# A 1-core transformer kernel: the opening of its attention shares transfers between two queues and puts one gated row's sum into the loop, and its scan rows take their steps in another order

## What was changed

In the scan stage, PE projects the values before the time steps, and DVE takes them in that order. DVE's scan of the values (`CS`) stands behind `XC` instead of before it. ACT normalises the next row (`normalise_new`), and PE turns it, in the body before the one that convolves it, so that `scaled_copy` is done there too. The logits are made ahead of `mp`, `grown` stands later, and `guess` stands ahead of `EDT`. The statistics on POOL have two operations fewer, and no gather is put between them.

In attention's opening, `store_high(1)`, half of the first step's key loads, all stores of the second half of the heads and `load_scoret(0)` are issued by ACT; SP keeps the rest. Row 0 of attention is turned in another bank (`xt0`), ahead of row 1's value projection, and DVE takes `z_low(0)` ahead of `add_gated0(1)`. The third gated row's value projection and sum are put into the loop's steps 0 and 1. The longer blocks that only moved are cut.

```diff
--- before.py
+++ after.py
+            def finish(eng, run, turn):
                 h, (rows, first, wide) = turn % 2, spans(turn)
                 eng.wait_ge(stats_done, counted(turn))
                 ch = Chain(eng, link_sem, turn * LINKS)
                 st = [ST[:, h, rows, k] for k in range(6)]
                 total, mean, less, var, a0, a1 = (v[:, h, rows] for v in (SUM, MEAN, LESS, VAR, A0, A1))
-                ve, half, root, sq = (v[:, h, wide] for v in (VE, HALF, ROOT, SQ))
+                ve, root, sq = (v[:, h, wide] for v in (VE, ROOT, SQ))
                 run.tensor_tensor(a0, st[2], st[5], ALU.add)
                 run.tensor_tensor(total, st[1], st[4], ALU.add)
                 ch.link(run.tensor_tensor(a1, st[1], st[4], ALU.subtract))
                 run.tensor_scalar(less, total, -0.5, None, ALU.mult)
-                run.tensor_scalar(a0, a0, 1.0 / D, None, ALU.mult)
-                ch.link(run.tensor_scalar(a1, a1, 0.5, None, ALU.mult))
+                run.tensor_scalar(a0, a0, 4.0 / D, None, ALU.mult)
                 ch.link(run.tensor_tensor(a1, a1, a1, ALU.mult))
                 ch.link(run.tensor_tensor(var, a1, a0, ALU.add))
                 if turn < B:
-                    run.tensor_scalar(VE[:, h, NEW], VAR[:, h, NEW], 1.0 + EPS_RMS, EPS_RMS * EPS_LN, ALU.mult, ALU.add)
-                ch.link(run.tensor_scalar(VE[:, h, first], var, EPS_LN, None, ALU.add))
+                    run.tensor_scalar(VE[:, h, NEW], VAR[:, h, NEW], 0.25 * (1.0 + EPS_RMS), EPS_RMS * EPS_LN, ALU.mult,
+                                      ALU.add)
+                ch.link(run.tensor_scalar(VE[:, h, first], var, 0.25, EPS_LN, ALU.mult, ALU.add))
                 eng.sem_inc(ve_ready, 1)
-                run.tensor_scalar(half, ve, -0.5, None, ALU.mult)
-                if meanwhile is not None:
-                    meanwhile()
                 eng.wait_ge(guessed, turn + 1)
                 ch.link(run.tensor_tensor(sq, root, root, ALU.mult))
-                ch.link(run.tensor_tensor(sq, sq, half, ALU.mult))
-                ch.link(run.tensor_scalar(sq, sq, 1.5, None, ALU.add))
+                ch.link(run.tensor_tensor(sq, sq, ve, ALU.mult))
+                ch.link(run.tensor_scalar(sq, sq, -0.5, 1.5, ALU.mult, ALU.add))
                 ch.link(run.tensor_tensor(root, sq, root, ALU.mult))
                 if turn < B:
                     run.tensor_tensor(MR[:, h, NEW], LESS[:, h, NEW], ROOT[:, h, NEW], ALU.mult)
...
@@ -791,7 +788,7 @@
                 by_chunk = lambda v: v.rearrange("p (c n) -> p c n", n=CHUNK)
                 spread = lambda v: v.unsqueeze(2).broadcast_to([P, CHUNKS, CHUNK])
                 NEWCHUNK = CT[:, CONST["newchunk"]]
-                PDT, PV, PVS, PG = range(4)
+                PV, PVS, PDT, PG = range(4)
 
                 with nc.Block() as block:
                     @block.sync
...
                                 cb.link(nc.vector.tensor_tensor(TV[:], E1[:], VIN[:], ALU.mult))
-                                cb.link(nc.vector.tensor_tensor_scan(out=CS[:], data0=NEWCHUNK, data1=TV[:],
-                                                                     initial=0.0, op0=ALU.mult, op1=ALU.add))
                             if a is not None:
                                 dve.wait_ge(conv_sig, a + 1)
                                 some_wait(dve, proj_done, 4 * (a - 1))
                                 nc.vector.scalar_tensor_tensor(out=XC[:, ah, :], in0=cv[:], scalar=CONV_B, in1=SC[:],
                                                                op0=ALU.add, op1=ALU.mult).then_inc(xc_ready, 1)
                             if b is not None:
+                                cb.link(nc.vector.tensor_tensor_scan(out=CS[:], data0=NEWCHUNK, data1=TV[:],
+                                                                     initial=0.0, op0=ALU.mult, op1=ALU.add))
                                 cb.link(nc.vector.tensor_tensor(BOUT[:], by_chunk(CS[:])[:, :, CHUNK - 1],
                                                                 by_chunk(E2[:])[:, :, CHUNK - 1], ALU.mult))
                                 dve.wait_ge(small_exp, b + 1)
...
@@ -883,12 +880,12 @@
                                 assert cb.n == NB, cb.n
                             if a is not None:
                                 ca = Chain(dve, chain_a, a * NA)
-                                dve.wait_ge(dt_exp, a + 1)
-                                nc.vector.tensor_scalar(EDT1[:], EDT[:], 1e4, 1.0, ALU.min, ALU.add).then_inc(dt_low, 1)
                                 dve.wait_ge(proj_done, 4 * a + PVS + 1)
                                 ca.link(nc.vector.tensor_tensor(ROTS[:], pvv[:], TURN, ALU.mult))
                                 nc.vector.sem_inc(turned_v, 1)
                                 ca.link(nc.vector.tensor_tensor(ROT[:], ROTS[:, 0, :], ROTS[:, 1, :], ALU.add))
+                                dve.wait_ge(dt_exp, a + 1)
+                                nc.vector.tensor_scalar(EDT1[:], EDT[:], 1e4, 1.0, ALU.min, ALU.add).then_inc(dt_low, 1)
                                 assert ca.n == NA, ca.n
                             if b is not None:
                                 dve.wait_ge(mixed, b + 1)
...
 
+                        def normalise_new(r, tiles):
+                            act.wait_ge(ln.ready, r + 1)
+                            some_wait(act, turned, r - 1)
+                            for u in tiles:
+                                nc.scalar.activation(XN[:, r % 2, u, :], X[:, r * TPB + u, :], ACT.Identity,
+                                                     scale=ln.rstd(r, RMS, u),
+                                                     bias=ln.minus(r, RMS, u)).then_inc(xn_ready, 1)
+
+                        def scaled_copy(r):
+                            act.wait_ge(turned, r + 1)
+                            some_wait(act, conv_done, r - 1)
+                            nc.scalar.activation(CV[:, r % 2, KC - 1:], tp[:], ACT.Identity,
+                                                 scale=NORM_SCALE).then_inc(scaled, 1)
+
+                        def grown(r, tiles):
+                            act.wait_ge(xn_ready, r * TPB + TPB)
+                            act.wait_ge(r1_ready, r + 1)
+                            for u in tiles:
+                                nc.scalar.activation(X[:, r * TPB + u, :], X[:, r * TPB + u, :], ACT.Identity,
+                                                     scale=R1P[:, r % 2, u:u + 1],
+                                                     bias=ln.minus(r, LN, u)).then_inc(x_plus, 1)
+
                         def body(b, h, a, c):
-                            ah = 1 - h
                             d = b - 2 if b is not None and b >= 2 else None
-                            if a is not None:
-                                act.wait_ge(ln.ready, a + 1)
-                                some_wait(act, turned, a - 1)
-                                for u in range(TPB):
-                                    if u == 2 and d is not None and d > 0:
-                                        logits_copy(d - 1)
-                                    nc.scalar.activation(XN[:, ah, u, :], X[:, bass.ds(a * TPB + u, 1), :], ACT.Identity,
-                                                         scale=ln.rstd(a, RMS, u),
-                                                         bias=ln.minus(a, RMS, u)).then_inc(xn_ready, 1)
-                                act.wait_ge(turned, a + 1)
...
@@ -963,44 +966,42 @@
                                 nc.scalar.activation(EN[:], NCD[:], ACT.Exp)
                                 nc.scalar.activation(EP[:], NCD[:], ACT.Exp, scale=-1.0).then_inc(small_exp, 1)
                                 some_wait(act, fg_ready, b)
+                                act.wait_ge(proj_done, 4 * b + PG + 1)
                                 nc.scalar.activation(GATE[:], pg[:], ACT.Sigmoid).then_inc(gate_ready, 1)
-                            if d is not None:
-                                normalise_final(d, range(2, TPB))
                             if a is not None:
                                 act.wait_ge(conv_done, a + 1)
                                 some_wait(act, xc_ready, a)
                                 nc.scalar.activation(SC[:], cv[:], ACT.Sigmoid, bias=CONV_B).then_inc(conv_sig, 1)
+                            if d is not None:
+                                normalise_final(d, range(2, TPB))
+                                final_copy(d)
                             nc.scalar.preload_act_table_set(LN_EXP)
-                            if d is not None:
-                                final_copy(d)
-
-                            def grown(tiles):
-                                for u in tiles:
-                                    t = a * TPB + u
-                                    nc.scalar.activation(X[:, bass.ds(t, 1), :], X[:, bass.ds(t, 1), :], ACT.Identity,
```

(159 more changed lines are left out.)

61 lines of the change are left out of this document (11 added, 50 removed).

## What the kernel has to compute

```python
def _layernorm(x, axis=-1, eps=1e-05):
    m = jnp.mean(x, axis=axis, keepdims=True)
    v = jnp.var(x, axis=axis, keepdims=True)
    return (x - m) / jnp.sqrt(v + eps)
...
        # _L0_attn_ref, the scan layer
        xn = _rmsnorm(x, norm_scale)
        xc = jax.lax.conv_general_dilated(xn.transpose(0, 2, 1), conv_w, window_strides=(1,), padding=[(K - 1, 0)], feature_group_count=D, dimension_numbers=('NCH', 'OIH', 'NCH'))
        xc = (xc + conv_b[None, :, None]).transpose(0, 2, 1)
        xc = xc * jax.nn.sigmoid(xc)
        dt_raw, v, gate_raw = jnp.split(xc @ in_proj_w, 3, axis=-1)
        dt = jnp.clip(jax.nn.softplus(dt_raw + dt_bias), 0.001, 2.0)
        gate = jax.nn.sigmoid(gate_raw)
        v_in = _rope(v.reshape(B, N, H, d_head), N, d_head, x.dtype).reshape(B, N, D) * dt
        L = jnp.clip(jnp.cumsum(la_ch, axis=2), -20.0, 0.0)      # la = -dt, in chunks of 32
        L_st = L - jnp.max(L, axis=2, keepdims=True)
        cum_scaled = jnp.cumsum(jnp.exp(-L_st) * v_ch, axis=2)
        chunk_out = jnp.exp(L_st) * cum_scaled
        # carries: a second, short scan over the 16 chunks
        final = chunk_out + carries[:, :, None, :] * jnp.exp(L)
        v_mix = jnp.einsum('bnhd,hm->bnmd', final.reshape(B, N, H, d_head), head_mix)
        return residual + v_mix.reshape(B, N, D) * gate @ out_proj_w
...
        # _L1_ffn_ref, the gated layer (x_prev is x moved by one token)
        xr = mu_r * x + (1.0 - mu_r) * x_prev
        xk = mu_k * x + (1.0 - mu_k) * x_prev
        r = jax.nn.sigmoid(xr @ W_r.T)
        return r * (jnp.square(jax.nn.relu(xk @ W_k.T)) @ W_v.T)
...
    x = x + 0.5 * _L0_ffn_ref(_layernorm(x, axis=-1), ...)        # 8 experts, 2 for each token
    x = x + _L0_attn_ref(_layernorm(x, axis=-1), ...)             # the scan layer, 8 rows of 512 tokens
    x = x + 0.5 * _L0_ffn_ref(_layernorm(x, axis=-1), ...)
    x = x + 0.5 * _L1_ffn_ref(_layernorm(x, axis=-1), ...)
    x = x + _L1_attn_ref(_layernorm(x, axis=-1), L1_attn_W_qkv, L1_attn_W_o)   # 16 heads, causal
    x = x + 0.5 * _L1_ffn_ref(_layernorm(x, axis=-1), ...)
    return x
```

## The kernel as it stood

| | |
|---|---|
| time, median of 3 runs | 1212.64 us (1210.55 to 1214.17) |
| the profiled execution's own time | 1206.56 us |
| its span in the trace | 1204.6 us |
| mean granted clock of PE | 0.927 |
| busy share of the span | PE 81%, DVE 68%, ACT 47%, POOL 37% |

### One profiled run, no edit

One profiled execution on the slowest core, in us unless ns is written; L12 is line 12 of the kernel. 1 busy time (PEld: TensorE's weight loads), 2 busy tenths in 40 slices (PEclk: granted clock), 3 DMA queues, 4 the chain that ended last, 5 costly groups with the idle time before them and its releaser, 6 DMA issues. The chain is left out here.

```text
span 1204.6 us, 20301 instructions
## 1 busy us (share of the span) xinstructions
PE 978.9 (81%) x6612; PEld 735.7 (61%) x6612; DVE 818.8 (68%) x1654; ACT 572.0 (47%) x1142; POOL 446.2 (37%) x942
## 2 busy tenths in 40 slices
PE   4479999982568664599999925899999999999986
PEld 4369999971224333599999914555555555555555
DVE  6668777742687885777777646767767675777736
ACT  1023333332566772133333354366656566665675
POOL 0054444407777330454444057133635313021011
PEclk9999999995788985699999967899999999999998
DMA  9312222212111000122222133534342442434202
GB/s 290 105 46 54 55 56 58 54 36 59 29 40 38 25 19 18 27 59 58 53 54 55 34 116 90 148 92 137 91 137 82 132 129 68 132 87 142 75 7 70
DMA packets 86518, 91.97 MB, mean 76 GB/s; under 512 B 20624, under 2 KB 57616, under 8 KB 86352
## 3 DMA queue, kind: packets, MB, share of 16 engines
q1 hardware_dynamic: 77328, 72.05, 20.1%
q0 software_dynamic: 9088, 18.63, 6.7%
HBM read 61.01 MB, written 30.67 MB: 76 GB/s over the span
## 5 line engine op out<-in xcount | busy, mean ns | idle before, releaser
L556 POOL DMA_INDIRECT m_XB<-xs_scratch,m_TOKEN x156 | 168.4, 1080 | 285.6 <-PE m_xp L655 147.2
L1557 ACT ACTIVATE a_PT<-a_scoret 128x512 f32<-128x512 f32 x320 | 185.6, 602 | 152.2 <-PE a_scoret L1731 116.7
L1340 DVE TENSOR_REDUCE a_RAW<-a_score 128x4 f32<-128x1024 f32 x128 | 155.0, 1215 | 94.1 <-PE a_score L1721 61.2
L721 POOL DMA_INDIRECT c_GB<-ys_scratch,SLOT x128 | 127.9, 999 | 100.9 <-issue 35.8
L629 ACT ACTIVATE m_G<-m_gp 128x512 f32<-128x512 f32 x156 | 93.6, 600 | 148.7 <-PE m_gp L668 145.6
L584 DVE TENSOR_TENSOR m_H<-m_up,m_G 128x512 f32<-128x512 f32 x156 | 107.2, 687 | 81.3 <-issue 71.3
L1718 PE MATMUL a_score<-a_KPAD,a_Q 128*128 128x512 f32 x320 | 149.7, 475 | 14.2 <-DMA a_KPAD<-qk_scratch 13.1
L685 PE MATMUL m_yp<-W,m_H 128*128 x1248 | 152.2, 275 | 1.9 <-DVE m_H L584 1.9
L1731 PE MATMUL a_scoret<-a_QPAD,a_K 128*128 128x512 f32 x320 | 151.2, 474 | 3.1 <-ACT a_PT L1557 2.7
L685 PEld LDWEIGHTS m_yp<-W,m_H 128*128 128x128 f32 x1248 | 146.2, 192 | 2.3 <-issue 2.3
L193 POOL TENSOR_TENSOR a_ln_m<-a_ln_ST 128x4 f32<-128x4 f32 x20 | 4.5, 223 | 270.3 <-DVE a_ln_ST L162 270.3
(11 more groups left out here) (345 smaller groups left out, 2092.9 us busy)
## 6 DMA issues: line engine op xcount, KB each, us to landing
ys_scratch<-m_Y SPq DMA_DIRECT2D x78, 128.0 KB, 1.8
a_Q<-qk_scratch SPq DMA_DIRECT2D x32, 256.0 KB
a_K<-qk_scratch SPq DMA_DIRECT2D x32, 256.0 KB
qk_scratch<-a_HI SPq DMA_DIRECT2D x28, 256.0 KB, 3.6
a_KPAD<-qk_scratch SPq DMA_DIRECT2D x128, 48.0 KB
a_QPAD<-qk_scratch SPq DMA_DIRECT2D x128, 48.0 KB
WS<-in_w_dram SPq DMA_DIRECT2D x2, 2048.0 KB, 12.9
qk_scratch<-a_LO SPq DMA_DIRECT2D x14, 256.0 KB, 4.0
```

Of the source, the lines that this page charges most:

```text
L556: nc.gpsimd.indirect_dma_start(XB[:, i % IN, t, :], None, XS, bass.IndirectOffsetOnAxis(ap=TOKEN[:, at:at + 1], axis=0)).then_inc(rows_in[ ...
L721: nc.gpsimd.indirect_dma_start(GB[:, at, :], None, YS, bass.IndirectOffsetOnAxis(ap=SLOT[j][:, t:t + 1], axis=0)).then_inc(fetched[at], 16)
L1340: nc.vector.tensor_reduce(out.rearrange("p o j -> p (o j)"), read, axis=AX.XY, op=ALU.max).then_inc(max_done, 1)
L1557: nc.scalar.activation(PT[:, s % 2, u, :], scoret[u % 2][:], ACT.Exp, scale=SCALE).then_inc(exp_done, 1)
```

## On the chip

Faster: a run takes 1.2% less time than it did.

The kernel takes 1198.43 us (median of 4, 1194.99 to 1201.09) where the kernel before took 1213.41 us beside it: a ratio of 0.9878, 95% interval [0.9844, 0.9913]. Faster, by 1.2%. The profiled execution has a span of 1192.8 us against 1204.6 us.

The account below looks back on a forecast made before the run. VectorE was taken to set mainly the scan rows' period, a chain attention's opening; 5 to 8 us from the stage plus 4 to 5 us from the opening gave 9 to 13, taken as 11 of 1212.6 us: 1201.5 us, between 1192 and 1211.

Parts of the forecast that it names:

- the row's waits on VectorE: Scan stage rows: ending waits before `s_ROTS` and `s_CV` wins 1.77 us, about 1 us lost at `s_DT`; 0.7 to 1.2 us left.
- values first as what ends the wait: Scan stage: projecting values before time steps ends VectorE's 1.08 us idle before `s_ROTS` in a row.
- the two operations taken from the statistics are off the path: Scan stage, GpSimd: removing two statistics operations is off the VectorE path that sets the row's period; no gain counted.
- counter-case: Scan stage and opening: later logarithm loses 1.3 us net in each of seven rows, scores late; about 1222 us, slower 0.10.
- fill and drain unchanged: Scan stage's start and end, outside its row periods: taken as unchanged, no gain counted.
- 4 to 5 us in attention's opening: Attention's opening: tanh and squaring, transfers and third row's sum together save 4 to 5 us.
- the tanh and the squaring beside it: Attention's opening: second gated row's tanh and its squaring leave the chain, saving about 1.2 us.
- the shared transfers: Attention's opening: two key loads and one store go to the other queue, saving about 1.2 us.
- the third gated row's sum: Attention's opening: third sum on VectorE and the matmuls it waits for are hidden in the loop, saving 1.5 to 2.5 us.

## Afterwards

### Why the prediction was right in its total and wrong in its parts

**The main cause.** Nearly the whole gain is in the scan stage: with that part alone the kernel took 0.9904 of the time before, with attention's part alone 0.9992. Within the stage it is the pair of GpSimd's shorter, unbroken statistics and the new orders on the other engines that shortens the rows. The stage's end, the start of VectorE's first step in the second experts, moved by 4.3 us with the statistics alone, by 0.5 us with the orders alone (with the next row still prepared in its own body), and by 11.8 us with both; the whole change made 12.8 us. In the seven stretches between the eight `s_FG`, VectorE's last product of a row, that was 0.9, 0.1, 6.8 and 7.2 us.

The traces show why neither does much alone. The next row's normalisation on ScalarE had three things to wait for: GpSimd's statistics, PE's projection of the gate, and for its second half the logits of an older row. In the kernel before the statistics came 1.3 to 2.1 us behind the projection in three of the six rows, and within half a microsecond of it in the other three. But in the four rows with logits the second half started only 1.4 to 1.7 us after the start of `s_FG`, behind the logits' copy, and it did so with the shorter statistics too; VectorE's 7.3 us before `s_ROTS` stayed at 7.1 us. With the orders alone the gather between the statistics' halves held one row for 21.99 us; this row makes 5.1 of the 6.6 us between that kernel's rows and those with both, in the one trace of each.

Which of the orders carries their share isn't shown. Values first, the row prepared ahead, and values first together with the later scan were each taken out and the gain stayed; the moves of the logits, the guess, the residual's matmul and ScalarE's wait for the gate were never taken out.

**Right: the row's waits on VectorE, and, partly by luck, their net.** The prediction took 1.77 us a row from the waits before `s_ROTS` and `s_CV`, gave about 1 us back at `s_DT`, and kept 0.7 to 1.2 us. The waits went from 7.3 and 4.3 us to none, 3.9 us came back before `s_DT`, and the rows lost 7.23 us in seven, 1.03 us a row. The luck is in the even share: five stretches lost 0.8 to 3.6 us and the last two grew by 0.70 and 1.37 us, and the net needs the statistics, which the prediction held to be off the path. It also left out PE's granted clock. The wait before `s_ROTS` was 0.2 us in rows at full clock and 2.3 us in rows at 0.82 and 0.83; a row at full clock went from 17.13 to 16.3 us, and rows at the lower clock from 19.3 to 20.0 us to 18.0 to 18.3 us.

**Wrong: values first as what ends the wait.** With the time steps projected first again and all else as changed, the kernel took 0.9882 of the time before against 0.9878 with values first, and the stage ended 2.1 us earlier. `s_ROTS` did not wait, for VectorE's 1.21 us scan of the values now stood between `s_XC` and it. With that scan put back too, the stage still ended at 454.86 us, but in another way: the first six rows ran at full clock, and the second to the fifth of them took 17.1 to 17.25 us, no shorter than the 17.13 us of the kernel before at that clock, while the whole change has 16.3 us there and 18.0 to 18.3 us at the lower clock. So the orders do make rows shorter at like clocks, and what they win a clock that isn't lowered can win as well; why it stayed up there isn't shown. Values first has a price: the exponential comes third, and the wait at `s_DT` is 3.9 us with it and 0.2 us without.

**Wrong: the two operations taken from the statistics are off the path.** With the longer statistics and the gather between their halves put back the ratio was 0.9980, the wait before `s_DT` 12.0 us instead of 3.9 us, and the stage's end at 467.29 us, all but 0.3 us of the gain gone. The prediction's own counter-case named the tie (the logarithm behind the next row's normalisation, behind GpSimd), but took it as a cost of the change and not as the reason why GpSimd's part matters. The prediction also left the removed gather out; the two operations and the gather were only put back together, so their shares stay open.

**Wrong: fill and drain unchanged.** The prediction took the time before the first `s_FG` (the fill) and after the last (the drain) as unchanged. The first `s_FG` came 3.07 us earlier. In the kernel before, ScalarE's guess was ready at 307.43 us, but the gather put between the halves kept GpSimd until 310.07 us; in the kernel after GpSimd goes on at 306.44 us. At the other end 2.46 us went: in the kernel before PE had the residual's matmul and the logits between the last `s_FG` and the projection that ends the row. From the end of that `s_FG` to the copy of `X` it was 4.43 us (451.63 to 456.06) and is 2.17 us (441.33 to 443.50). Part of that was moved rather than saved: the last `s_FG` now waits 3.4 us for `mp` instead of 2.2 us, as PE does those matmuls ahead of it.

**Wrong: 4 to 5 us in attention's opening.** The prediction gave 1.2 us to the tanh and the squaring beside it, 1.2 us to the shared transfers and 1.5 to 2.5 us to the third gated row's sum. The tanh left the chain, and from the first gated row's relu to the first high half (`a_HI`) it is 14.2 us instead of 16.0 us. The transfers gave nothing: 8.6 us from the low halves to the first score before and after, for the store and the load that are waited for took 1.67 and 0.47 us longer, beside each other on two queues. Up to the loop's first exponential nothing was won with the third row's sum: 18.0 us from the first maximum in both. In the kernel before that sum came only behind this exponential (771.20 and 769.50 us), so what it is worth later is told by whole times alone. From the scan stage's end to the loop's first exponential it is 301.9 us before and 299.8 us after: about 2 us, where 4 to 5 us were forecast. The kernel with attention's part alone lies at 0.9992 [0.9970, 1.0015], which leaves room for these 2 us and excludes the forecast term (0.996).

So a forecast of 11 us met a measured 15 us (0.9878, 11 to 19 us by its interval) with the scan stage underestimated, 5 to 8 us for 12.8 us (7.2 us in the rows, and 5.5 us in fill and drain taken as nothing), and the opening overestimated, 4 to 5 us for about 2 us. In the traces the kernel after is 14.9 us ahead at the loop's first exponential (769.50 and 754.56 us); what it has at the end varies with the loop from execution to execution.

### What to carry to other kernels

Where an engine in a ring of engines waits for several results that arrive close together, price an edit by the latest one that stays. Here the statistics alone took 0.9 us from seven rows and the orders alone 0.1 us, and both together 6.8 us. An edit that looks off the path must be priced again after the other edits of the same change, because they may put a reader of its result ahead of something critical. In an undo experiment put back the neighbours as well: four short activations left in another place were worth 18.5 us at the stage's end and nearly gave a false cause. And compare rows at like granted clock: two kernels ended the stage within 0.1 us of each other, one with shorter rows at either clock and one with rows as long as before that ran at full clock.

### What the runs showed of the hardware that was not expected

Small GpSimd operations stretched to the end of VectorE's scan of the values, which ran beside them, in seven rows of the kernel before. One of them (timeline):

```profile
397.97 1.28 DVE L862 TENSOR_TENSOR_SCAN s_CS<-CT,s_TV 128x512 f32<-128x512 f32 x1
398.13 1.12 POOL L252 TENSOR_TENSOR s_ln_m<-s_ln_ST 128x8 f32<-128x8 f32 x1
```

An operation that takes 0.20 us elsewhere took 1.12 us and ended with the scan, at 399.25 us. The Trainium skill, GPSIMD Engine Reference, section Specifications, says that GpSimd's SBUF interfaces are shared with VectorE, with contention where the VectorE instruction has two SBUF inputs; this trace agrees, as the scan reads `CT` and `s_TV`. When VectorE takes its scans thus moves the statistics too, which no sum of busy times shows.

From the end of the scan stage to the end of the span it took 737.0 us before, 738.0 us after, 742.1 us with the scan part alone, whose code from there on is that of the kernel before, and between 734.6 and 745.3 us over all kernels. Most of that lies in attention's loop, here the copies of its contexts from the first to the last of 32, before and in the kernel with the scan part alone:

```profile
L1562 ACT ACTIVATE a_CTX<-a_ctxp x32: 592/603/606, 788.3 to 1162.0; 128x512 f32<-128x512 f32 x32
```

```profile
L1568 ACT ACTIVATE a_CTX<-a_ctxp x32: 592/605/607, 772.4 to 1154.1; 128x512 f32<-128x512 f32 x32
```

That is 373.7 and 381.7 us for the same code, far more than the 2 us that attention's opening won. What decides it stays open. It is why the marks inside the trace separate the theories better here than the spans do: kernels with the same scan stage ended it at 467.56 and 466.73 us, and at 454.80 and 454.58 us. It may be why the ratio of the run with the orders alone (0.9957, 5 us) is more than its stage's end shows (0.5 us).
